# Split rows turned by transposing transfers through memory, with three banks each for gate and up products

**Profiler page.** The page is one execution under the profiler, slowest core; times in us unless marked ns, Lnnn a source line. Parts: engine busy times, 40 slices in busy tenths (PEclk is TensorE's granted clock), DMA queues, the critical chain, the costliest instruction groups (busy, mean ns, idle before and its releaser), DMA issues.

```text
span 806.6 us, 16944 instructions
## 1 busy us (share of the span) xinstructions
PE 687.9 (85%) x5564; PEld 421.1 (52%) x5564; DVE 576.7 (71%) x1979; ACT 470.7 (58%) x832; POOL 286.2 (35%) x477
## 2 busy tenths in 40 slices
PE   5466799999999999999998798899867977778894
PEld 5452354554554554555554444445456766566652
DVE  3895677679788678678689876867356675565785
ACT  2341276666676677677666665666654746554652
POOL 3013022122222322322322366832525026666353
PEclk8685599999999999999999999999998999998998
DMA  8001043423110011011010011100213234443232
GB/s 218 25 13 28 1 129 90 128 56 96 33 39 7 25 21 27 26 20 27 5 40 8 24 47 40 37 19 20 72 51 112 80 106 124 124 131 99 83 89 76
DMA packets 83156, 48.32 MB, mean 60 GB/s; under 512 B 19912, under 2 KB 79968, under 8 KB 83072
## 3 DMA queue, kind: packets, MB, share of 16 engines
q1 hardware_dynamic: 51232, 24.95, 12.1%
q10 hardware_dynamic: 27744, 13.90, 6.1%
q0 software_dynamic: 4096, 8.40, 3.2%
HBM read 22.44 MB, written 20.32 MB: 53 GB/s over the span
## 4 chain that ended last, share of the span: by engine, by line
PE 37%; DVE 26%; issue 11%; ACT 7%; SPq 4%; another core or an unknown queue 4%; POOL 2%; DMA 2%; ACTq 0%; DVEq 0%; POOLq 0%
DVE junk L1247 10%; PE bank L935 7%; PE bank L903 5%; PE bank L919 4%; PE bank L921 3%; PE bank L920 3%; DVE ql L1226 3%; SPq L779 3%; DVE al L1413 3%; PE bank L892 2%; ACT qh L1133 2%; PE bank L890 2%; PE bank L891 2%; DVE qh L1416 2%
## 5 line engine op out<-in xcount | busy, mean ns | idle before, releaser
L1247 DVE CUSTOM_DVE_ANT_0 junk<-bank,causal 128x512 bf16<-128x512 f32 (+3 forms) x512 | 223.3, 484 | 63.3 <-PE bank L903 62.2
L1150 ACT ACTIVATE p_sb<-bank,inv_scale 128x512 f32<-128x512 f32 (+1 forms) x384 | 221.6, 614 | 49.9 <-PE bank L921 39.5
L839 POOL TENSOR_SCALAR_AFFINE_SELECT p_sb<-p_sb 128x384 f32<-128x384 f32 x128 | 67.8, 530 | 310.9 <-ACT p_sb L1150 310.3
L903 PE MATMUL bank<-ah,qh 128*128 128x512 f16 (+3 forms) x512 | 136.6, 312 | 31.0 <-DVE low L1247 29.5
L920 PE MATMUL bank<-ql,ah 128*128 128x512 f16 (+3 forms) x512 | 153.5, 300 | 0.0
L921 PE MATMUL bank<-qh,al 128*128 128x512 f16 (+3 forms) x512 | 153.0, 300 | 0.0
L919 PE MATMUL bank<-qh,ah 128*128 128x512 f16 (+3 forms) x512 | 147.3, 301 | 0.4 <-ACT p_sb L1150 0.4
L1133 ACT ACTIVATE qh<-bank 128x512 f16<-128x512 f32 x128 | 76.4, 597 | 81.0 <-PE bank L892 77.6
L1226 DVE TENSOR_TENSOR ql<-bank,qh 128x512 f16<-128x512 f32 x128 | 88.2, 689 | 46.2 <-ACT qh L1133 42.6
L903 PEld LDWEIGHTS bank<-ah,qh 128*128 128x128 f16 x512 | 51.3, 100 | 92.4 <-DVE low L1247 54.8
L1413 DVE SCALAR_TENSOR_TENSOR al<-bank,gu_scale,al 128x512 f32<-128x512 f32 x69 | 51.6, 748 | 47.7 <-ACT al L1174 30.3
(11 more groups left out here) (228 smaller groups left out, 1212.5 us busy)
## 6 DMA issues: line engine op xcount, KB each, us to landing
ys_dram<-ql ACTq DMA_DIRECT2D x25, 256.0 KB
xs_dram<-causal ACTq DMA_DIRECT2D x7, 832.0 KB, 4.7
mh<-xs_dram SPq DMA_DIRECT2D x14, 256.0 KB
ml<-xs_dram SPq DMA_DIRECT2D x11, 256.0 KB
wst<-in_Wkqv SPq DMA_DIRECT2D x8, 264.0 KB, 5.3
x_sb<-in_x SPq DMA_DIRECT2D x8, 256.0 KB, 6.0
sums<-oT SPq DMA_DIRECT2D x128, 2.0 KB
o_all<-oT SPq DMA_DIRECT2D x128, 16.0 KB
```

The source lines that it names most:

```text
L839: nc.gpsimd.affine_select(out=three, in_=three, compare_op=ALU.is_ge, fill=0.0, base=0, pattern=[[0, 3], [1, P]], channel_multiplier=-1).t ...
L903: last = nc.tensor.matmul(m.psum[M_BANK[n % 2]][:, at:at + w], qh[:, u % RING, i * P:(i + 1) * P], m.ah[:, seg(b, N, w)], start=True, stop ...
L1150: nc.scalar.activation(p_sb[v % P_RING][:, S_AT[k]:S_AT[k] + S_WIDTH[k]], m.psum[S_BANK[k]][:, 0:S_WIDTH[k]], ACT.Exp, scale=m.inv_scale[: ...
L1247: last = nc.vector.tensor_tensor_reduce(out=junk[:, (3 * u + k) % 2, at:at + w], in0=m.psum[M_BANK[(3 * u + k) % 2]][:, at:at + w], in1=m. ...
```

**Old kernel.**

- median of 3 runs: 802.65 us (802.62 to 809.8)
- profiled execution, its time and span: 808.4 us, 806.6 us
- PE, DVE, ACT, POOL busy in the span: 687.9, 576.7, 470.7, 286.2 us
- PE busy, 150 to 250 us (attention): 95.28 of 100 us
- PE busy, 600:650, 650:700, 700:750 (experts): 40.81, 40.10, 38.28 of 50 us each
- DVE busy in the same three: 32.48, 29.72, 29.80 us
- `x_sb<-in_x` load, 256 KB, issue to landing: 6.0 us
- `p_sb<-ys_dram,place` gathers on POOL: 64 of 1,019 ns

**Computes.**

```python
def attn(x, Wkqv, bkqv, Wp, bp):                    # D=128, H=16, DH=8
    y = einsum('bnd,hde->bhne', x, Wkqv) + bkqv[None, :, None, :]
    k, q, v = y[..., :D], y[..., D:2*D], y[..., 2*D:]
    A = softmax(where(tril, einsum('bhnd,bhmd->bhnm', q, k) / sqrt(D), -inf))
    sa = einsum('bhnm,bhmd->bnhd', A, v).reshape(B, N, D)
    return sa @ Wp + bp

def ffn(x, ...):
    shared = (silu(x @ shared_gate.T) * (x @ shared_up.T)) @ shared_down.T
    scores, idx = top_k(sigmoid(x @ router_w.T + routing_bias), 2)
    w = scatter(idx, scores / sum(scores))          # (tokens, 8)
    g, u = silu(einsum('th,ehi->tei', x, gate_w)), einsum('th,ehi->tei', x, up_w)
    return shared + einsum('tei,eih,te->th', g * u, down_w, w)

x = x + attn(layernorm(x), ...)
x = x + ffn(layernorm(x), ...)
```

**Change tried.** The normalized rows are split before they are turned: `rows` holds a row's high and low float16 halves side by side. Per sequence, the split rows are stored to memory and loaded again by transfers that transpose (`turn_rows`), which fill `xh` and `xl`. The indirect sends move the split rows, and a quad is loaded by two transposing transfers, directly into the operands of its matmuls; TensorE's transposes and the split of a quad are gone. The bank that they used and another make three pairs of banks for gate and up products; the down products move to the banks of the attention's sums and of the small products (one of them only as long as the other is still in use), and run four units behind. The attention's products, their sums and the inverses pass through memory in few transfers instead of many small ones, with steps one to five slots later.

```diff
-STEPS = {"rinv": 0, "mult": 1, "proj": 3, ..., "norm": 9, "hn_T": 11, "xl": 12, "logits": 14}
+STEPS = {"rinv": 1, "mult": 3, "proj": 4, ..., "norm": 10, "split": 12, "logits": 16}
-LAST_PART_STEPS = {"sort": 11, ..., "expert": 19, "send": 19}
+LAST_PART_STEPS = {"sort": 16, ..., "expert": 24, "send": 24}
...
-X_RING, GU_RING, LATE = 4, 4, 3
+X_RING, GU_RING, LATE, DEEP = 4, 6, 4, 3
...
+first_down = [min(FFN_AT + u + LATE for u, unit in enumerate(units) if unit.job == j and unit.finishes) for j in range(len(jobs))]
+for j in range(len(jobs)):
+    job_bank.append(0 if first_down[j] <= T_LAST + 1 else 1 - job_bank[-1])
...
-    GB, UB, XB, YB = (0, 1), (2, 3), 4, (5, 6)
+    GB, UB, YB = (0, 2, 4), (1, 3, 5), (O_BANK, T_BANK)
...
+            def store_products(g):
                 sp.wait_ge(oT_ready, g + 1)
...
-                for j in range(GROUP):
-                    h = r * GROUP + j
-                    rows = slice(h * DH, (h + 1) * DH)
-                    sp.dma_start(sums[rows, :], oT[g % 2][32 * j + DH:32 * j + V1, :]).then_inc(sums_placed[g % 2], 16)
-                    sp.dma_start(o_all[rows, :], oT[g % 2][32 * j:32 * j + DH, :]).then_inc(o_placed[g % 2], 16)
+                sp.dma_start(m.o_dram[g * P:(g + 1) * P, :], oT[g % 2][:, :]).then_inc(o_stored[g % 2], 16)
...
+            def turn_rows(b):
+                sp.wait_ge(xl_ready, b + 1)
+                sp.dma_start(m.x_dram[b * N:(b + 1) * N, :].rearrange("(t p) d -> p t d", p=P), rows[:, b % HN_RING, :, :]).then_inc(x_stored, 16)
+                sp.wait_ge(x_stored, 16 * (b + 1))
...
+                for k, x in enumerate((xh, xl)):
+                    sp.dma_start_transpose(x[:, seg(b, N)], m.x_dram[b * N:(b + 1) * N, k * D:(k + 1) * D]).then_inc(x_turned, 16)
...
                 if q >= X_RING:
-                    sp.wait_ge(xs_T, q - X_RING + 1)
-                sp.dma_start(xs(q)[:, 0:quad.n * D].rearrange("p (j d) -> p j d", d=D), m.xs_dram[quad.part][quad.rows, :].rearrange("(j p) d -> p j d", p=P)).then_inc(xs_loaded[q % X_RING], 16)
+                    sp.wait_ge(gate_up, quad_ends[q - X_RING])
+                for k, x in enumerate((xsh, xsl)):
+                    sp.dma_start_transpose(x[:, q % X_RING, 0:quad.n * P], m.xs_dram[quad.part][quad.rows, k * D:(k + 1) * D]).then_inc(xs_loaded[q % X_RING], 16)
...
-                if (b := batch_at("hn_T", t)) is not None:
-                    turn("hn_T", b)
-                    pe.wait_ge(hn_ready, b + 1)
-                    for i in range(TB):
-                        last = nc.tensor.transpose(bank_t[:, i * P:(i + 1) * P], hn[:, b % HN_RING, i, :], m.ident[:, :])
...
-            def transpose(quad):
...
-                for i in range(quad.n):
-                    last = nc.tensor.transpose(m.psum[XB][:, i * P:(i + 1) * P], xs(q)[:, i * P:(i + 1) * P], m.ident[:, :])
...
-                else:
-                    pe.wait_ge(gu_ready, u - 1)
+                if u >= DEEP:
+                    pe.wait_ge(gu_ready, u - DEEP + 1)
...
                     if unit.a == 0:
-                        pe.wait_ge(xsl_ready, quad.q + 1)
+                        pe.wait_ge(xs_loaded[quad.q % X_RING], 16 * 2 * (quad.q // X_RING + 1))
```

More of the change, by code:

```diff
@@ L477 @@
 PLACE_LATE = -(-(PV_AT - LOW_AT) // GROUP)
[L478 to L481, removed]
+STEPS = {"rinv": 1, "mult": 3, "proj": 4, "stats": 5, "aggr": 6, "newton0": 7, "newton1": 8, "newton2": 9, "norm": 10, "split": 12, "logits": 16}
+LAST_STEPS = {"rinv": 2, "mult": 5, "proj": 6, "stats": 7, "aggr": 7, "newton0": 8, "newton1": 8, "newton2": 9, "norm": 9, "split": 11, "logits": 15}
+PART_STEPS = {"sort": 18, "count": 26, "weigh": 27, "rank": 28, "place": 29, "expert": 30, "send": 30}
+LAST_PART_STEPS = {"sort": 16, "count": 20, "weigh": 21, "rank": 22, "place": 23, "expert": 24, "send": 24}
 def step_at(name, b):
@@ L528 @@
 T_USES = sorted([(LOW_AT + GROUP * g, "low", g) for g in range(GROUPS)] + [(W_SUM_AT, "w_sum", 0)]
-                + [(step_at(name, b), name, b) for name in ("proj", "hn_T", "logits") for b in range(B)]
+                + [(step_at(name, b), name, b) for name in ("proj", "logits") for b in range(B)]
                 + [(part_step_at(name, g), name, g) for name in ("count", "rank") for g in range(PARTS)])
@@ L573 @@
 UNITS_F = len(units)
[L574 to L577, removed]
+quad_ends = [max(u + 1 for u, unit in enumerate(units) if unit.quad is quad) for quad in quads]
+LAST_TURN = next(q for q in range(X_RING, len(quads)) if FFN_AT + quad_ends[q - X_RING] >= step_at("split", B - 1))
+T_LAST = max(t for t, _, _ in T_USES)
+first_down = [min(FFN_AT + u + LATE for u, unit in enumerate(units) if unit.job == j and unit.finishes) for j in range(len(jobs))]
+job_bank = []
+for j in range(len(jobs)):
+    job_bank.append(0 if first_down[j] <= T_LAST + 1 else 1 - job_bank[-1])
+before_job = [max((i for i in range(j) if job_bank[i] == job_bank[j]), default=None) for j in range(len(jobs))]
 SLOTS = FFN_AT + UNITS_F + LATE + 2
@@ L677, in body @@
     wraw = [x[:, LATE_X:TOK].bitcast(F32) for x in (xh, xl)]
-    hn = sb("hn", [P, HN_RING, TB, D], F32)
+    hn = sb("hn", [P, TB, D], F32)
+    rows = sb("rows", [P, HN_RING, TB, 2 * D], F16)
     onT = sb("onT", [P, N], F32)
-    hst = sb("hst", [P, N], F32)
     bn = sb("bn2", [P, TB, 6], F32)
@@ L704, in body @@
     weight = sb("weight", [P, 2, TILES], F32)
-    half = X_RING * N
-    xsh, xsl = (m.ah[:, k * half:(k + 1) * half].rearrange("p (r n) -> p r n", n=N) for k in range(2))
-    sg, gu = (m.al[:, k * half:(k + 1) * half].bitcast(F32).rearrange("p (r n) -> p r n", n=N) for k in range(2))
+    xsh, xsl = (w[:, :, :].rearrange("p h d -> p (h d)").rearrange("p (r n) -> p r n", n=N) for w in (m.mh, m.ml))
+    sg, gu = (x[:, 0:2 * DEEP * N].bitcast(F32).rearrange("p (r n) -> p r n", n=N) for x in (m.ah, m.al))
     guh, gul = qh[:, 0:GU_RING, :], qh[:, GU_RING:2 * GU_RING, :]
     yst = ql[:, 0:2 * X_RING, :].rearrange("p r n -> p (r n)").bitcast(F32).rearrange("p (r n) -> p r n", n=N)
-    xs_halves = [w[:, :, :].rearrange("p h d -> p (h d)").bitcast(F32).rearrange("p (r n) -> p r n", n=N) for w in (m.mh, m.ml)]
-    def xs(q):
-        return xs_halves[q % X_RING // 2][:, q % 2, :]
     def yg(t):
@@ L730, in body @@
      zero_filled, w_max_ready, w_sq_ready, w_chain, scales_ready, wh_ready, wl_ready,
-     t_filled, t_taken, r_placed, rinv_ready, on_ready, bn_chain, post_chain, rstd_ready, hn_ready, xh_ready, ex_ready, xl_ready,
+     t_filled, t_taken, r_placed, rinv_ready, on_ready, bn_chain, post_chain, rstd_ready, hn_ready, xh_ready, ex_ready, xl_ready, x_turned, x_stored, o_placed, sums_placed, r_stored,
      sort_chain, picked_ready, place_ready, experts_known,
      gate_up, silu_ready, gu_ready, guh_ready, gul_ready, y_done, y_taken, yst_ready,
-     xs_T, xsh_ready, xsl_ready, half_added, out_ready, out_stored) = (sem(n) for n in names)
-    o_placed = [sem(f"o_placed{k}") for k in range(2)]
-    sums_placed = [sem(f"sums_placed{k}") for k in range(2)]
+     half_added, out_ready, out_stored) = (sem(n) for n in names)
+    o_stored = [sem(f"o_stored{k}") for k in range(2)]
     w_loaded = [sem(f"w_loaded{k}") for k in range(2)]
@@ L760, in _, with gather_products @@
             PER_BATCH = H // GROUP
-            def place_products(g):
-                b, r = divmod(g, PER_BATCH)
+            def store_products(g):
                 sp.wait_ge(oT_ready, g + 1)
-                if b >= 1 and r == 0:
+                sp.dma_start(m.o_dram[g * P:(g + 1) * P, :], oT[g % 2][:, :]).then_inc(o_stored[g % 2], 16)
+            def gather_products(b):
+                for k in range(2):
+                    sp.wait_ge(o_stored[k], 16 * PER_BATCH // 2 * (b + 1))
+                if b >= 1:
@@ L774, in spread_inverses @@
+                sp.dma_start(sums[:, :], heads[:, DH, :]).then_inc(sums_placed, 16)
+                sp.dma_start(o_all[:, :], heads[:, 0:DH, :]).then_inc(o_placed, 16)
             def spread_inverses(b):
                 sp.wait_ge(rinv_ready, b + 1)
+                sp.dma_start(m.r_dram[b * P:(b + 1) * P, :], rinv[:, :]).then_inc(r_stored, 16)
+                sp.wait_ge(r_stored, 16 * (b + 1))
                 if b >= 1:
                     sp.wait_ge(on_ready, b)
-                for d in range(DH):
-                    sp.dma_start(r_all[d:P:DH, :], rinv[:, :]).then_inc(r_placed, 16)
+                inverses = m.r_dram[b * P:(b + 1) * P, :].rearrange("(h c) n -> h (c n)", h=H)
@@ L793, in _ @@
                 if g >= PLACE_LATE:
-                    place_products(g - PLACE_LATE)
+                    store_products(g - PLACE_LATE)
                     if (g - PLACE_LATE) % PER_BATCH == PER_BATCH - 1:
+                        gather_products((g - PLACE_LATE) // PER_BATCH)
                         spread_inverses((g - PLACE_LATE) // PER_BATCH)
+                for b in range(B):
```

(115 more changed lines are left out.)

49 lines of the change are left out of this document (24 added, 25 removed).

**Forecast.** TensorE was taken as full in the attention; in the experts' 207 us, 134 were matmuls, 73 transposes and waiting. Gains of 18, 9 and 5 us less 4 given back led to 775 us, range 750 to 808.

**Outcome.** Change in run time: +1.2%.

The changed kernel takes 816.2 us, the median of 10 runs (808.93 to 820.6), against 804.88 us of the kernel before in 10 runs (802.62 to 811.93). The ratio is 1.0122, with a 95% interval of 1.008 to 1.0165 (the medians alone give 1.014): slower, where faster was forecast. The profiled execution has a span of 813.5 us.

A forecast was written before the change was run, and what follows sets the result against it.

The forecast's parts named there:

- Attention fills TensorE and gains little: Attention: TensorE is full there, so the change gains little; only eight transposes go, 5 us, partly hidden.
- the eight transposes: Attention: transposes of the normalized rows that leave TensorE, 5 us, partly hidden.
- Transposes off TensorE, 18 us: Experts: 28 four-block transposes at about 0.65 us leave TensorE, with the wait for ScalarE and VectorE, 18 us.
- 9 us of bank waits: Experts: third bank pair and fourth unit of distance cut 10.5 us of waits for VectorE's product; 9 counted.
- the 32 that were counted as gains: Gains claimed: 18 us for transposes, 9 for bank waits, 5 elsewhere, before 4 given back.
- Waiting with no visible releaser ... should mostly stay.: Experts: such waits, 6.6 us in the cited rows, should mostly stay, as instructions and addresses are unchanged.
- Four microseconds given back at the end: Kernel end: 4 us lost, as last gathers and sums end the kernel and early jobs' down products share one bank.
- The strongest way to the other side, slow transposing transfers: Experts' quad loads: unpriced transposing transfers might be slow, giving about 835 us; any slower outcome had chance 0.13.
- the rival: Experts: a quad's two transfers take 7 us of one queue, 28 quads 196 us; no chance of its own.

**Why the prediction was wrong.**

The forecast was 775 us, 4% faster; the changed kernel took 816.2 us against 804.88, 1.2% slower (1.008 to 1.0165).

**The main cause is in the attention, in a step of one line: GpSimd's multiplication of the products by the inverses moved to one slot ahead of TensorE's projection, where it had stood two ahead (steps 3 and 4 instead of 1 and 3).** At the end of each of the first seven sequences TensorE stood still until the values were there, 13.2 us in seven waits, about 1.9 us each; the kernel before has 4.0 us of such waits. Putting the multiplication back to two slots ahead, with all else of the change kept, gave 793.92 us, 1.3% faster than the kernel before (ratio 0.987, 0.9829 to 0.991); moving it to one slot ahead in the kernel before made that 2.9% slower (1.0292). That swing, from 1.2% slower to 1.3% faster, is some 20 of the 41 us between the forecast and the measured time. The other half is mainly a gain of the experts that did not arrive, told below.

The windows from 150 to 560 us put the cause in matmuls done and clock (busy us and, in brackets, instructions of PE, PEld, which is TensorE's weight load, DVE, ACT and POOL; then the granted clock as a share of 2.4 GHz, DMA share, GB/s). The kernel before:

```profile
150.00:560.00 410.00, 383.01 (x3011) 205.06 (x3013) 321.46 (x1246) 274.42 (x490) 145.13 (x274) 1.00 0.13 34
```

The changed kernel:

```profile
150.00:560.00 410.00, 377.82 (x2916) 198.22 (x2915) 311.21 (x1203) 264.07 (x472) 139.87 (x266) 0.98 0.18 57
```

The changed kernel with the multiplication put back:

```profile
150.00:560.00 410.00, 387.83 (x3074) 205.18 (x3073) 320.26 (x1257) 276.37 (x495) 146.87 (x281) 1.00 0.19 59
```

With the multiplication put back, 3,074 matmuls are done in that stretch instead of 2,916. The last of the 128 splits of a projected head, which marks the end of the attention, starts at 537.2 us, 19.8 us earlier than in the changed kernel (557.0). 2.4 of the 19.8 us lay ahead of the first split (59.4 against 57.0). The other 17.4 fit two terms: 11.1 us of waits for the multiplied values in this window, and the granted clock. In stretches of 10 us of the changed kernel it was below 1.00 at 300 to 310 (0.83), 460 to 480 (0.92 and 0.91) and 490 to 510 (0.96 and 0.70), which by an estimate from these figures costs 6.8 us; with the multiplication put back it was 1.00 in every stretch. Two of the six waits in the window, which ended at 303.8 and 499.9 us, had the low clock behind them; the fall at 460 to 480 stands behind a wait of 1.4 us for another value.

Point by point:

- *"Attention fills TensorE and gains little"*, with the eight transposes counted as a gain of up to 5 us. This step failed: it has no cost for the new steps of the attention. As TensorE was full there, the new waits were paid in full; the new step table was not read for what each engine now meets. The attention of the changed kernel ended 8.8 us later than that of the kernel before (557.0 and 548.2), and with the multiplication put back 11.0 us earlier (537.2). Two more profiles with the attention of the kernel before have its end at 542.1 and 545.3 us, so the gain is 5 to 11 us.
- *Transposes off TensorE, 18 us, and 9 us of bank waits.* The mechanism was right: the transposes are gone and the waits of the gate and up products for a bank fell from 10.5 to 1.2 us. With GpSimd's indirect sends (of the last two parts) and gathers left out of both kernels, the experts took 184.3 us with the change and 202.3 without, so 18.0 us are there to be had in such kernels, not the 32 that were counted as gains. With these transfers in place only 6.3 us arrive, or 8.5 with the multiplication put back.
- *"Waiting with no visible releaser ... should mostly stay."* This term was mis-sized. Such waits grew from 19 to 33 us after 560 us. They come and go with GpSimd's indirect transfers: leaving these out took them to 2.4 us in the changed kernel and 0.2 us in the kernel before, and the kernels then took 755 and 759 us. So the change does not bring them in, as the kernel before has them too, but with it they take more time. They are not what made the change slower: with the multiplication put back they are 36 us, and that kernel is faster than the kernel before. Why they grew was not separated. In the kernel before they are 26 us with the last part's routing alone put five slots later, but also 23.5 us with the multiplication alone moved, in one profile each.
- *Four microseconds given back at the end.* The size came out, the reason only in part. The end behind the last unit's VectorE product grew from 11.9 to 16.3 us, but not by gathers and sums: the last sums take 4.0 us in either kernel. The down products, which now run four units behind, start for the last time 8.4 us after that product instead of 4.2. What the forecast also missed is that the last part's routing and sends, five slots later, cost time by themselves: in the kernel before, that alone took 809.93 us against 802.46 (1.0084, 1.0047 to 1.0121).
- *The strongest way to the other side, slow transposing transfers.* They were not it. With the quads loaded by plain transfers of the same bytes the changed kernel took 812.72 us, ratio 1.0113 against 1.0122. A quad's two transposing loads keep the queue for 2.5 us, where the rival supposed 7; when they land no row shows.

**What to carry to other kernels.**

When a change renumbers the steps of a pipeline, read each pair of producer and consumer in the new table: how many slots apart they stood, how many they stand now, and what else the producer does first in its slot. One slot of distance is not a slot of time when the producer's own slot ends late. Here, on an engine that was full, a wait of 2 us was paid in full, and behind two of the waits it was paid again as some us at half clock; a gain on a stage that is waiting for something else is not collected until that something is gone.

**What the runs showed of the hardware.**

In this case TensorE ran matmuls more slowly while GpSimd issued indirect transfers, with waits for which the profile shows no releaser. Two windows of the changed kernel's experts (columns as above):

```profile
620.00:670.00 50.00, 44.65 (x522) 39.38 (x521) 37.83 (x100) 33.19 (x56) 5.54 (x7) 1.00 0.57 118
670.00:712.00 42.00, 30.06 (x227) 20.75 (x226) 13.77 (x23) 13.46 (x24) 29.57 (x28) 0.76 0.39 105
```

With GpSimd almost idle PE does 522 matmuls in 50 us, 10.4 each microsecond, with 1.1 us of such waits; with 28 indirect transfers it does 227 in 42 us, 5.4 each microsecond, with 10.7 us of them and a clock of 0.76. The DMA share is higher in the first window, so it is not the load of the DMA engines as such. The changed kernel without the indirect sends of the last two parts and without the gathers shows that the late windows are not slow in themselves:

```profile
670.00:754.00 84.00, 75.38 (x846) 61.91 (x844) 71.74 (x148) 52.25 (x90) 4.32 (x68) 0.97 0.44 100
```

That is 10.1 matmuls each microsecond. The transfers alone do not make it 5.4, though: from 670 to 712 us the kernel before has 26 of them, and does 345 matmuls, 8.2 each microsecond, at a clock of 1.00. In the changed kernel's slow window, groups of two to four matmuls start some 0.75 us apart:

```profile
673.58 0.22 PE L1064 MATMUL bank<-wl,qh 128*128 x1 [0.48 <-issue]
...
674.31 0.22 PE L1064 MATMUL bank<-wl,qh 128*128 x1 [0.40 <-issue]
...
675.06 0.22 PE L1062 MATMUL bank<-wh,qh 128*128 x1 [0.37 <-issue]
```

What of the transfers does this, and why it takes more time in the changed kernel, stays open.
